# The three parts of k stored in runs of four positions: content products read four neighbouring elements, k's relative products read single ones

## What was changed

The tile `ks`, and the parts of k in `parts` on the way to it, are laid out as (head, position / 4, sequence, position % 4) in place of (head, position, sequence). q's tiles stay. The evictions of k's parts iterate in the new order; the bytes and the DMAs are the same. The content products read k in runs of four elements (8 bytes); `relq` reads single elements (2 bytes) 8 bytes apart.

```diff
+RUN = 4
...
-        ks4 = [t[:, :].rearrange("p (h l b) -> p h l b", l=S, b=GB) for t in ks]
+        ks5 = [t[:, :].rearrange("p (h x b y) -> p h x b y", x=S // RUN, b=GB, y=RUN) for t in ks]
...
-        def part(k, e):
-            return parts3[:, k, e * TOK:(e + 1) * TOK].rearrange("p (l b) -> p l b", b=GB)
-        def product(bank):
+        def part(use, k, e):
+            tile = parts3[:, k, e * TOK:(e + 1) * TOK]
+            if use == "k":
+                return tile.rearrange("p (x b y) -> p x b y", b=GB, y=RUN)
+            return tile.rearrange("p (l b) -> p l b", b=GB)
+        def product(use, bank):
+            if use == "k":
+                return ps[bank][:, :].rearrange("p (b x y) -> p x b y", b=GB, y=RUN)
             return ps[bank][:, :].rearrange("p (b l) -> p l b", b=GB)
...
-                    ins = mm(ps[bank][:, i * HB:(i + 1) * HB], eqw[0:KR1, S - 1 - m:TW - m], ks4[g % 2][0:KR1, :, m, :],
+                    ins = mm(ps[bank][:, i * HB:(i + 1) * HB], eqw[0:KR1, S - 1 - m:TW - m], ks5[g % 2][0:KR1, :, m // RUN, :, m % RUN],
                              start=True, stop=True)
...
-                    mm(dst, qs4[g % 2][0:KR, u, :, b], ks4[g % 2][0:KR, u, :, b], start=True, stop=False)
+                    mm(dst, qs4[g % 2][0:KR, u, :, b], ks5[g % 2][0:KR, u, :, b, :], start=True, stop=False)
```

More of the change, by code:

```diff
@@ L520, in first_part @@
                     act.wait_ge(out_done[e], n_out)
-                copy(part(0, e), product(bank)).then_inc(part0, 1)
+                copy(part(use, 0, e), product(use, bank)).then_inc(part0, 1)
             def second_part(g, e, i, use):
                 act.wait_ge(left_in, 4 * g + 2 * i + e + 1)
-                copy(part(1, e), product(bank_of(use, e))).then_inc(part1, 1)
+                copy(part(use, 1, e), product(use, bank_of(use, e))).then_inc(part1, 1)
             def k_first(g, e):
@@ L705, in left_over @@
                 dve.wait_ge(part0, 4 * g + 2 * i + e + 1)
-                tile = product(bank_of(use, e))
-                vec.tensor_tensor(tile, tile, part(0, e), ALU.subtract).then_inc(left_in, 1)
+                tile = product(use, bank_of(use, e))
+                vec.tensor_tensor(tile, tile, part(use, 0, e), ALU.subtract).then_inc(left_in, 1)
             def last_part(g, e, i, use):
@@ L711, in last_part @@
                 bank = bank_of(use, e)
-                vec.tensor_tensor(part(2, e), product(bank), part(1, e), ALU.subtract).then_inc(empty[bank], 1)
+                vec.tensor_tensor(part(use, 2, e), product(use, bank), part(use, 1, e), ALU.subtract).then_inc(empty[bank], 1)
             def k_left(g, e):
```

## The computation

```python
content = jnp.einsum('bhld,bhmd->bhlm', q, k)
rel_k = jnp.einsum('bhld,lmd->bhlm', q, a_k)      # a_k = Ek[rel]
rel_q = jnp.einsum('bhmd,lmd->bhlm', k, a_q)      # a_q = Eq[rel]
pos_pos = jnp.einsum('lmd,lmd->lm', a_q, a_k)
logits = (content + rel_k + rel_q + pos_pos) * scale
attn = jax.nn.softmax(logits, axis=-1)
out = jnp.einsum('bhlm,bhmd->bhld', attn, v) + jnp.einsum('bhlm,lmd->bhld', attn, a_v)
```

## Where the time went without the edit

| what | value |
|---|---|
| median of 3 runs | 2386.12 us (2383.64 to 2388.38) |
| profiled execution, its own time | 2390.26 us |
| its span | 2388.4 us |
| mean granted TensorE clock | 0.963 |
| busy TensorE (PE) | 2143.7 us, 90% |
| busy VectorE (DVE) | 1644.1 us, 69% |
| busy ScalarE (ACT) | 1416.3 us, 59% |
| busy GpSimd (POOL) | 1148.0 us, 48% |
| L913 content matmuls | x2048, 506.0 us busy, mean 283 ns |
| L887 relq matmuls | x4096, 157.4 us busy, mean 194 ns |
| L899 relk matmuls | x4096, 135.2 us busy, mean 193 ns |
| L829 transposes of rk | x2048, 514.2 us busy, mean 301 ns |

### Profiler output for the unedited kernel

One profiled execution on the slowest core, in us unless ns is written; L12 is line 12 of the kernel. 1 busy time (PEld: TensorE's weight loads), 2 busy tenths in 40 slices (PEclk: granted clock), 3 DMA queues, 4 the chain that ended last, 5 costly groups with the idle time before them and its releaser, 6 DMA issues.

```text
span 2388.4 us, 74078 instructions
## 1 busy us (share of the span) xinstructions
PE 2143.7 (90%) x29954; PEld 1745.3 (73%) x29954; DVE 1644.1 (69%) x6587; ACT 1416.3 (59%) x2401; POOL 1148.0 (48%) x971
## 2 busy tenths in 40 slices
PE   0599999999999999999999999999999999999994
PEld 0477777787777777777777777778777777877873
DVE  2467777676777667767767777766777776777662
ACT  0366665566666566666566666656666656666661
POOL 4355555444655444554544455544455444445330
PEclk9799999999999999999999999999999999999997
DMA  2355454344454344445334545434444533444411
GB/s 66 89 117 116 98 123 103 90 102 116 102 117 118 83 102 110 108 106 124 88 92 110 117 101 121 112 91 100 108 111 106 125 86 92 110 116 99 116 37 45
DMA packets 243071, 243.22 MB, mean 102 GB/s; under 512 B 154363, under 2 KB 222123, under 8 KB 230315
## 3 DMA queue, kind: packets, MB, share of 16 engines
q1 hardware_dynamic: 236586, 221.70, 40.0%
q0 software_dynamic: 6144, 16.79, 2.6%
HBM read 137.66 MB, written 100.68 MB: 100 GB/s over the span
## 4 chain that ended last, share of the span: by engine, by line
PE 48%; DVE 13%; DMA 13%; POOL 11%; issue 7%; SPq 4%; ACT 1%; POOLq 0%; DVEq 0%; ACTq 0%
PE ps L829 16%; PE ps L848 11%; DMA tyt<-in_types 8%; PE ps L841 7%; POOL rows L462 6%; PE ps L937 5%; PE ps L913 5%; DMA o_dram<-xrk 5%; POOL h L493 3%; SPq L408 3%; DVE rq L750 3%; DVE bn L665 2%; PE ps L899 2%; DVE rows L674 2%; POOL rstd L451 1%
## 5 line engine op out<-in xcount | busy, mean ns | idle before, releaser
L488 POOL TENSOR_TENSOR rq<-rq,mx 128x512 f32<-128x512 f32 x512 | 552.3, 1094 | 726.5 <-DVE mx L750 722.0
L913 PE MATMUL ps<-ks,qs 96*128 96x128 bf16 x2048 | 506.0, 283 | 87.7 <-DVE mx L750 87.7
L750 DVE CUSTOM_DVE_ANT_0 rq<-ps,rq 128x128 f32<-128x128 f32 x2048 | 464.2, 284 | 93.8 <-PE ps L829 92.6
L505 ACT ACTIVATE rk<-ps 128x512 f32<-128x512 f32 x832 | 482.6, 632 | 61.5 <-PE ps L899 31.2
L829 PE MATMUL ps<-ident,rk 128*128 128x128 f32 x2048 | 514.2, 301 | 0.0
L829 PEld LDWEIGHTS ps<-ident,rk 128*128 128x128 f32 x2048 | 306.0, 149 | 53.0 <-issue 19.6
L913 PEld LDWEIGHTS ps<-ks,qs 96*128 96x128 bf16 x2048 | 241.1, 118 | 124.9 <-DVE mx L750 95.0
L829 PE MATMUL ps<-ident,rq 128*128 128x128 f32 x2048 | 322.3, 285 | 1.2 <-ACT rk L505 1.0
L562 ACT ACTIVATE rq<-rq 128x1024 f32<-128x1024 f32 x256 | 270.3, 1056 | 78.6 <-POOL rq L488 78.6
L829 PEld LDWEIGHTS ps<-ident,rq 128*128 128x128 f32 x2048 | 257.7, 149 | 50.4 <-issue 41.7
L505 ACT ACTIVATE parts<-ps 128x512 bf16<-128x512 f32 x256 | 148.5, 593 | 241.6 <-DVE ps L707 124.6
(11 more groups left out here) (82 smaller groups left out, 3790.5 us busy)
## 6 DMA issues: line engine op xcount, KB each, us to landing
o_dram<-xrk SPq DMA_DIRECT2D x128, 256.0 KB, 4.8
k_dram<-parts SPq DMA_DIRECT2D x64, 384.0 KB, 2.8
ks<-k_dram SPq DMA_DIRECT2D x64, 384.0 KB, 5.7
q_dram<-parts SPq DMA_DIRECT2D x64, 384.0 KB, 6.8
qs<-q_dram SPq DMA_DIRECT2D x64, 384.0 KB, 5.2
ks<-k_dram SPq DMA_DIRECT2D x64, 256.0 KB, 7.2
qs<-q_dram SPq DMA_DIRECT2D x64, 256.0 KB, 6.5
orel<-o_dram SPq DMA_DIRECT2D x32, 512.0 KB
```

The source lines that it names most:

```text
L488: gps.tensor_tensor(part, part, mx[:, GB * u:GB * (u + 1)].unsqueeze(2).broadcast_to([P, GB, S]), ALU.subtract).then_inc(centred, 1)
L505: return nc.scalar.activation(dst, src, ACT.Copy)
L750: ins = vec.tensor_tensor_reduce(out=rq3[:, n, :], in0=ps[bank][:, b * S:(b + 1) * S], in1=rq3[:, n, :], scale=1.0, scalar=LOWEST, op0=ALU ...
L913: mm(dst, qs4[g % 2][0:KR, u, :, b], ks4[g % 2][0:KR, u, :, b], start=True, stop=False)
```

## A guess before measuring

TensorE was taken as 90% busy but only partly on the path, with a chain through DMA, gather and residual ending its wait. 43 us off and about 32 us on made 11 us faster, 2375 us, range 2340 to 2412.

## Measured

Change in run time: +1.4%.

The kernel became slower: 2418.01 us (median of 4 runs, 2417.4 to 2419.6) against 2384.88 us for the kernel before in the same runs (2379.13 to 2388.38). The ratio is 1.0137, with a 95% interval of 1.0125 to 1.0150. The forecast was 2375 us.

What follows compares the result with a forecast made beforehand.

Steps and rivals of the forecast that it cites:

- the price of both reads: On TensorE, relq was to take 53 to 62 ns in place of 35; each content product was to save about 50 ns.
- The evictions of k's parts in the new order: Evictions of k's parts move as many elements as before; nothing was counted for them.
- the 28 content products behind TensorE's wait for VectorE: Logits stage: these lie on the path, so their saving gives 1.4 us per group, about 43 us over 31 groups.
- the 36 products ahead of the wait: Logits stage, content products run before TensorE's 3.08 us idle for VectorE: their saving only lengthens that idle.
- the path of the loss: Longer relq delays the fourth weigh_rel, its eviction, DMAs and residual: 0.8 to 1.6 us per group, 25 to 50 us.
- The strongest way to the other side: Strided q weights or VectorE's additions keep half the content saving, relq takes 62 ns: 2413 us; chance of slower 0.37.

## Review

### Why the prediction was wrong

The main cause of the loss is that k's relative products (`relq`), reading single elements of 2 bytes 8 bytes apart, take about 60 ns in place of 35. With that half of the change alone the kernel took 2420.66 us against 2388.14, a ratio of 1.0137, and the whole change has the same ratio. The gain of the other half was real on TensorE (a content product with its transpose went from 0.23 to 0.17 us) and worth 30 us alone (2358.45 us), but nothing beside the first half.

**Right: the price of both reads.** 53 to 62 ns were forecast for `relq`, 58 to 62 were measured; 50 ns were forecast to be saved per content product, about 58 were. The evictions of k's parts in the new order were counted at nothing. The two kernels that keep that order and make only 16 or 12 of a group's content products fast were 4 and 18 us faster than the kernel before, so the order costs nothing that shows; no run had it alone.

**Wrong: that the 28 content products behind TensorE's wait for VectorE are on the path and give 1.4 us per group, 43 us in all.** This is the step that failed. TensorE is nearly always busy there, but VectorE is too (10.11 of 10.20 us in that stretch of the kernel before, against 10.15 of TensorE). As far as `mrows`, the normalised rows that TensorE transposes for the feed-forward part, the end was set by VectorE: from the end of the residual through the statistics and logits to `mrows` it took 12.86 to 12.88 us in all seven kernels compared. With only the 16 products of that stretch made fast the kernel gained 4 us of the 29 that TensorE's path would have given. The 12 products behind it gave 18 us when they alone were fast. So the counted 43 us were 22, and with some 8 us, by subtraction, from the 36 products ahead of the wait, counted at nothing, all 64 gave 30. That is about 13 us of the 43 between forecast and result. The other 30 were lost because this gain was added to the loss as if the two were independent (below).

**Wrong: the path of the loss; that its size came out is luck.** The forecast let the longer `relq` delay the residual through the fourth `weigh_rel` (the product of the probabilities with the relative values), its eviction, the DMAs and the fetch of the next tokens, by 0.8 to 1.6 us per group, about 32 us. With `relq` alone slow the kernel lost 32.5 us. The eviction did end 1.45 us later in its group, but the last of its DMAs landed at 15.27 us in place of 15.24, and the token types at 24.94 in place of 25.29: the delay did not pass the DMAs. It took another way. In the kernel before GpSimd idled 1.5 us ahead of the first gather in the median group, in most groups for the token types. In the kernel after the gather follows the centring of the first heads' logits by 0.16 us. So the path goes from all 128 `relq` products, 2.55 us longer in their stage, through `relk`, the projection of v, the first logits and their centring to the gather and the residual. The gather's old wait for the DMA takes up the first part of that, and the residual ended 1.13 us later with `relq` alone slow and 1.55 with the whole change.

**Missed: that even the remaining gain is given back when `relq` is slow.** Against the kernel with slow `relq` alone, the group of the changed kernel gains 0.72 us behind the transposes of `mrows`, but its residual ends 0.42 us later, and TensorE comes to those transposes 0.63 us after `mrows` is ready instead of at once. The first of these can be followed in the traces: the faster first logits let the first gather start 0.41 us sooner, onto the two passes of VectorE over `h` (last section), and the first two gathers then take 3.62 us together, where with slow `relq` alone they take 2.79. No run isolated it. The second is the lower granted clock behind the wait, 0.70 against 0.83: filling the wait with other work brought TensorE back to `mrows` in time (48.63 us into the group against 48.57), and the median group ended 0.33 us sooner. But that group still took 71.33 us, against 70.27 in the kernel before, and the kernel's time did not change (2417.56 us), so the clock is not the main cause of the loss. The mean group ended only 0.10 us sooner: in three of the 28 groups the clock fell behind the new wait for `mrows` (0.76 from the transposes to the gate, 1.00 in the others), and the gate began 1.55 us later than in the others.

The strongest way to the other side had been put at 2413 us, 1 us outside the stated range, by `relq` at 62 ns (48 us) and half of the content saving kept by the q weights or by VectorE (21 us). The time was 2418, but by other terms: `relq` alone cost 32.5 us and nothing of the saving showed. VectorE did keep its part; the q side kept nothing that shows, since a content product came down to about 60 ns.

### What to carry to other kernels

Where two engines are both busy for the whole of a stretch, work saved on one of them counts only if the other is not the one that hands over at its end: here 16 faster products were worth 4 us in place of 29. Follow the hand-over (here `mrows`, ready 0.07 us before TensorE took it) rather than the busy share or the last long wait. A trade between two stages is not even: the slower stage pays what the slack of the next hand-over leaves (2.55 us became 1.13 at the residual), and the faster one is paid only where its engine is the last to arrive. And a gain that was measured alone is not a term of a sum: here -30 us and +33 us made +33 us.

### What the runs showed of the hardware

**The step of the moving data.** 64 columns took 35 ns in runs of four bfloat16 (2 bytes each) and 58 to 62 ns as single elements 8 bytes apart; 128 columns took about 60 and 120 ns. With the weights unchanged and strided in both kernels, the step of the moving data alone doubles the time of the content product at full clock. At half the granted clock the pair of content product and transpose took 0.32 us in both kernels (start to start behind the wait), so the step cost nothing there. The timeline of PE before:

```profile
1183.05 0.31 PE L913 MATMUL ps<-ks,qs 96*128 96x128 bf16 x1
...
1183.37 0.31 PE L913 MATMUL ps<-ks,qs 96*128 96x128 bf16 x1
```

and after:

```profile
1195.28 0.31 PE L920 MATMUL ps<-ks,qs 96*128 96x128 bf16 x1
...
1195.60 0.31 PE L920 MATMUL ps<-ks,qs 96*128 96x128 bf16 x1
```

The Trainium skill, in "SBUF — State Buffer", Specifications (TRN2), gives cache lines of 16 bytes, wants at least two hits per line for full bandwidth, and puts a penalty on each cross to a new line. An 8-byte step has two elements in such a line, and yet the read took twice as long (58 to 62 ns against 35): two hits per line did not give full bandwidth here, and the measurement decides. The single elements also cross to a new line after every two and the runs after every four, which fits the penalty; no run here tells the two apart.

**Gathers beside VectorE.** GpSimd's gather takes 0.95 us as a rule, beside logits among others. Where VectorE runs an addition and a multiplication over `h`, both operands in SBUF, the first one took 2.20 us in the group shown of the kernel before and 2.68 in that of the kernel after (medians of 26 groups: 1.82 and 2.67). The timeline of DVE in the kernel after has them at the time of the first gather (1183.07 to 1185.75):

```profile
1182.72 2.03 DVE L777 TENSOR_TENSOR h<-ot,orel 128x1024 f32<-128x1024 f32 x1
...
1184.78 1.23 DVE L783 TENSOR_TENSOR h<-h,rden 128x1024 f32<-128x1024 f32 x1
```

With slow `relq` alone these passes begin 0.40 us after the first gather does, not before it, and the delay falls on two gathers, in the timelines of DVE and GpSimd:

```profile
1183.35 1.87 DVE L778 TENSOR_TENSOR h<-ot,orel 128x1024 f32<-128x1024 f32 x1
...
1185.25 1.23 DVE L784 TENSOR_TENSOR h<-h,rden 128x1024 f32<-128x1024 f32 x1
```

```profile
1182.95 1.11 POOL L470 DMA_INDIRECT rows<-in_word,idt  x1 [0.16 <-issue]
1184.37 1.68 POOL L470 DMA_INDIRECT rows<-in_word,idt  x1 [0.31 <-issue]
1186.36 0.95 POOL L470 DMA_INDIRECT rows<-in_word,idt  x1 [0.30 <-issue]
```

The Trainium skill, in "GPSIMD Engine Reference", Specifications, says that GpSimd's SBUF interfaces are shared with VectorE, with contention for instructions that read two SBUF inputs. These rows agree with it: the gathers beside the two passes are the long ones (1.11 to 2.68 us), the others take 0.95. No run here moved the two apart altogether to test it.
